# Routed experts in gathered blocks of 128 tokens, interleaved with window attention, on eight cores

### What is the reference?

```python
xn = layernorm(x)                      # x: 8 x 2048 x 1024, float32
x = x + attn(xn) + ffn(xn)

# attn: two branches of shifted window attention (windows 10 and 20, 8 heads each), then a feed-forward
xi = rmsnorm(xn @ down_w + down_b, norm1_w)                  # 1024 -> 512
xc = concat(branch(xi[:256]), branch(xi[256:])) @ up_w + up_b  # 512 -> 1024
y = xn + xc
attn = y + gelu(rmsnorm(y, norm2_w) @ ffn_w1 + b1) @ ffn_w2 + b2   # 1024 -> 2048 -> 1024

# ffn: 8 experts, each token uses the two with the highest logits
logits = silu(t @ rw1 + rb1) @ rw2 + rb2
w = softmax over the top 2 logits, 0 elsewhere
eh = silu(t @ ew1[e] + eb1[e])                               # 1024 -> 2048, for all 8 e
ffn = t + sum_e w[:, e] * (eh[e] @ ew2[e] + eb2[e])          # 2048 -> 1024
```

### Which lines change?

The router and the gates choose two experts per token as before. Now the 4096 (token, expert) pairs are given places in 39 blocks of 128 rows. The blocks stand in eight groups of 5, 7, 6, 5, 5, 4, 4 and 3; expert 0 has the first group, the others are ranked by their number of tokens on that core. An expert that needs more blocks than its group has takes unused blocks of other groups; a block whose expert isn't that of the block before loads its weights again (`reload`, whose index lies beyond the bounds, so that no rows move, where the expert stays the same). Places, token numbers and weight rows are worked out on the core with about a hundred small VectorE operations and two matmul sums. The normalised rows go to DRAM; each block gathers its 128 rows by an indirect DMA, transposes them, runs both layers, and stores its rows to DRAM. In the same loop the block carries one attention tile, in pieces between the matmuls. Layer one now streams 128 tokens for each weight piece. Weights for the next group come by indirect DMA while the group before runs (`ahead`), in eight pieces of 1024 KB as they land. Up projection, feed-forward and the sum of all terms come last; each token's two expert rows are gathered from DRAM there.

```diff
+CAPS = [5, 7, 6, 5, 5, 4, 4, 3]
+NP = sum(CAPS)
...
     @block.gpsimd
...
+        def gather(p):
+            if p >= 3:
+                e.wait_ge(t_ps, p - 2)
+            e.indirect_dma_start(XG[p % 3][:, :], None, xnd.ap(),
+                                 bass.IndirectOffsetOnAxis(ap=IDX[:, p: p + 1], axis=0),
+                                 bounds_check=rows_max, oob_is_err=False).then_inc(d_g[p % 3], 16)
+
+        def reload(p, layer):
+
+            b = GROUP[p] % 2
+            dst, src, s = (W1, "e1w", d_c1) if layer == 1 else (W2, "e2w", d_c2)
+            for h in range(2):
+                e.indirect_dma_start(dst[b][:, 8192 * h: 8192 * h + 8192], None, CN[src].ap(),
+                                     bass.IndirectOffsetOnAxis(
+                                         ap=CIX[:, NP * h + p: NP * h + p + 1], axis=0),
+                                     bounds_check=half_max, oob_is_err=False).then_inc(s[h], 16)
...
+        for p in range(NP):
+            g, i = GROUP[p], p - STARTS[GROUP[p]]
+            last = i == CAPS[g] - 1
+            units = [u for u in range(8)]
+            per = 3 if CAPS[g] == 3 else 2
+            mine = units[per * i: per * i + per]
+            if i == 0:
+
+                if g:
+                    e.wait_ge(l2_ps, p)
...
+            for u in mine[:1]:
+                ahead(g + 1, u)
+            if p + 3 < NP:
+                gather(p + 3)
+            if not last:
+                e.wait_ge(l1_ps, 16 * (p + 1))
+                reload(p + 1, 1)
...
+            for u in mine[1:]:
+                ahead(g + 1, u)
+            if not last:
+                e.wait_ge(l2_ps, p + 1)
+                reload(p + 1, 2)
...
     @block.tensor
...
+        for p in range(NP):
+            g, b = GROUP[p], GROUP[p] % 2
+            if first_of_group(p):
+                for q in range(4):
+                    e.wait_ge(d_w1[b][q], 16 * (g // 2 + 1))
+            if p == 0 or not first_of_group(p):
+                for h in range(2):
+                    e.wait_ge(d_c1[h], 16 * CHECKS[p])
+            e.wait_ge(xgt_s, p + 1)
+            for q in range(4):
+                n = 4 * p + q
+                if n >= 2:
+                    e.wait_ge(eh_s, 4 * (n - 1))
+                for mm in range(4):
+                    m = 4 * q + mm
+                    for k in range(8):
+                        i = e.matmul(bank(n % 2)[:, 128 * mm: 128 * mm + 128],
+                                     W1[b][:, 2048 * k + 128 * m: 2048 * k + 128 * m + 128],
+                                     XGT[:, 128 * k: 128 * k + 128], start=(k == 0), stop=(k == 7))
+                    i.then_inc(l1_ps, 1)
+                if q == 0 and p < NG:
+                    qkv(p)
+                if q == 2 and p < NG:
+                    scores(p)
...
+            for q in range(4):
+                e.wait_ge(eh_s, 16 * p + 4 * q + 4)
+                for k in range(4 * q, 4 * q + 4):
+                    for h2 in range(2):
+                        i = e.matmul(bank(2 + h2), EHT[:, 128 * k: 128 * k + 128],
+                                     W2[b][:, 1024 * k + 512 * h2: 1024 * k + 512 * h2 + 512],
+                                     start=(k == 0), stop=(k == 15))
+                if q == 3:
+                    i.then_inc(l2_ps, 1)
+                if q == 0 and 1 <= p <= NG:
+                    probs_t(p - 1)
+                if q == 1 and p + 1 < NP:
+                    block_t(p + 1)
+                if q == 2 and 1 <= p <= NG:
+                    values(p - 1)
+                if q == 3 and 1 <= p <= NG:
+                    project(p - 1)
...
     @block.vector
...
+        for p in range(NP):
+            if p:
+                out_copy(p - 1)
+            if p < NG:
+                qkv_copy(p)
+                softmax(p)
+            if p + 1 < NP:
+                rows_copy(p + 1)
+            if p < NG:
+                norm(p)
+        out_copy(NP - 1)
...
     @block.scalar
...
+        for p in range(NP):
+            if 2 <= p <= NG + 1:
+                projected(p - 2)
+            hidden(p)
+            if p < NG:
+                expo(p)
+            if 1 <= p <= NG:
+                probs(p - 1)
+                heads(p - 1)
+
+            e.wait_ge(set_s, 1)
+            then(e.activation(JUNK[0:1, 0:1], ONE[0:1, 0:1], AF.Silu))
```

More of the change, by code:

```diff
@@ new lines, in build_consts @@
+    put("rb2", np.asarray(inp["L0_ffn_rb2"], np.float32)[None, :])
+    put("eps", np.array([[1e-5, 1e-6]], np.float32))
+    put("part", np.arange(128, dtype=np.float32)[:, None])
+    put("kmask", (np.arange(128)[:, None] // 32 == np.arange(4)[None, :]).astype(np.float32))
+    put("ie", np.arange(8, dtype=np.float32)[None, :])
+    put("keyc", np.array([[1e6, -1, -2, -3, -4, -5, -6, -7]], np.float32))
+    put("capst", np.array([CAPS + STARTS], np.float32))
+    put("ioff", np.array([[q - STARTS[GROUP[q]] for q in range(NP)]], np.float32))
@@ L105 @@
[L105 to L112, removed]
+    bs[:, 160:240] = np.tile(am, (1, 8))
+    c["bs"] = bs
+    c["ub"] = np.ascontiguousarray(
+        np.broadcast_to(np.asarray(inp["L0_attn_up_b"], np.float32), (128, 1024)))
@@ new lines, with first_of_group @@
+TILES = []
+for _t in range(17):
+    for _br in range(2):
+        _tok = (5, 10)[_br] + 120 * _t
+        TILES.append((_br, 120, _tok, [(0, 120 if (_br == 0 or _t < 16) else 118, _tok)]))
+TILES.append((0, 10, None, [(0, 3, 2045), (5, 5, 0)]))
+TILES.append((1, 10, 0, [(0, 10, 0)]))
+NG = len(TILES)
+UPC = [int(v) for v in np.cumsum([2 * len(t[3]) for t in TILES])]
+def first_of_group(p):
+    return p == 0 or GROUP[p] != GROUP[p - 1]
+CHECKS = [int(v) for v in np.cumsum([1 if (p == 0 or not first_of_group(p)) else 0 for p in range(NP)])]
@@ new lines, in build_nc @@
+    buf = [o, o + 65536]
+    o += 131072
+    expert_base = o
+    W1, W2 = [None, None], [None, None]
+    for b in range(2):
+        W1[b], n = at(f"W1_{b}", [128, 16384], BF16, buf[b])
+        W2[b], n = at(f"W2_{b}", [128, 16384], BF16, n)
+    XG = [None] * 3
+    for i in range(3):
+        XG[i], o = at(f"XG{i}", [128, 1024], BF16, o)
+    XGT, o = at("XGT", [128, 1024], BF16, o)
+    EHT, o = at("EHT", [128, 2048], BF16, o)
+    YO = [None, None]
+    YO[0], o = at("YO0", [128, 1024], BF16, o)
@@ new lines, in _ @@
+        for c in range(2):
+            load_x(c)
+        e.dma_start(CB[:, :], CN["cb"].ap()).then_inc(d_cb, 16)
+        for c in range(2, 4):
+            load_x(c)
+        e.dma_start(CF[:, :], CN["cf"].ap()).then_inc(d_cf, 16)
+        for c in range(4, NTC):
+            load_x(c)
+        for c in range(NTC):
+            e.wait_ge(xt_s, c + 1)
+            e.dma_start(xnd.ap()[128 * c: 128 * c + 128, :],
+                        XT[:, 1024 * (c % 4): 1024 * (c % 4) + 1024]).then_inc(d_xnd[c % 4], 16)
@@ L342, in _ @@
+        for c in range(4):
+            load_xn(c)
+        for c in range(4):
+            load_xr(c)
+        for s in range(NNT):
+            if s < 3:
+                for c in range(4 * s + 4, 4 * s + 8):
+                    load_xn(c)
+                for c in range(4 * s + 4, 4 * s + 8):
+                    load_xr(c)
+            for t in range(4):
+                store_tile(4 * s + t)
+        for i in range(8):
+            e.wait_ge(d_out[i], 64)
     @block.gpsimd
     def _(e):
-        def load(dst, src, k, s):
-            e.dma_start(dst[:, :].rearrange("p (k m) -> p k m", k=k),
-                        CN[src].ap().rearrange("(k p) m -> p k m", p=128)).then_inc(s, 16)
@@ new lines, in _ @@
+        e.wait_ge(idx_s, 1)
+        for i in range(4):
+            e.wait_ge(d_xnd[i], 64)
+        for p in range(3):
+            gather(p)
+        e.wait_ge(wix_s, 1)
+        for q in range(4):
+            e.wait_ge(d_w1[0][q], 16)
+        reload(0, 1)
+        for q in range(4):
+            e.wait_ge(d_w2[0][q], 16)
+        reload(0, 2)
+        for p in range(NP):
[7 more added lines that the diff above has]
+                    e.wait_ge(l2_ps, p)
+                else:
+                    e.wait_ge(dn_ps, 16)
+                    e.wait_ge(lg_ps, NTC)
+                    e.wait_ge(bp_ps, 1)
+            for u in mine[:1]:
[5 more added lines that the diff above has]
+                reload(p + 1, 1)
+            if p == NP - 2:
+                e.wait_ge(up_in, UPC[-1])
+                e.wait_ge(pj_ps, 2 * NG)
+                e.dma_start(WUP[:, :], CN["uw"].ap()).then_inc(d_up, 16)
+            for u in mine[1:]:
[3 more added lines that the diff above has]
+                reload(p + 1, 2)
@@ new lines, in down, with router @@
+        def down(nt):
+            e.wait_ge(xf_s, 4 * nt + 4)
+            for m in range(4):
+                n = 4 * nt + m
+                if n >= 2:
+                    e.wait_ge(sq_s, n - 1)
+                for k in range(8):
+                    i = e.matmul(bank(4 + n % 2), WDOWN[:, 512 * k + 128 * m: 512 * k + 128 * m + 128],
```

(242 more changed lines are left out.)

1595 lines of the change are left out of this document (724 added, 871 removed).

### What did one profiled run look like?

How to read it: one execution, slowest core, us unless ns; L and a number is a source line. 1 busy time by engine, 2 the same in 40 slices (tenths; PEclk the granted TensorE clock), 3 DMA queues, 4 the chain that set the end, 5 groups by cost and what they waited for, 6 DMA issues and landing times.

```text
span 3103.7 us, 27970 instructions; the slowest of 8 cores (2829.1 to 3103.7 us)
## 1 busy us (share of the span) xinstructions
PE 2602.5 (84%) x11344; PEld 1118.8 (36%) x11344; DVE 547.2 (18%) x699; ACT 615.0 (20%) x999; POOL 61.6 (2%) x80
## 2 busy tenths in 40 slices
PE   1863242269798799999999999999999999999999
PEld 1321121124333344444444444444444444343333
DVE  5125546640410001000000010000000000000000
ACT  2422232312021111211112212111111111111212
POOL 0000000000001000000000000000000000000000
PEclk9976555579999999988888999888888888888888
DMA  6020000060003700600600420330060024003000
GB/s 139 14 43 0 1 1 1 1 109 1 1 1 49 114 1 2 107 1 0 109 1 0 68 41 1 46 64 0 1 109 1 0 42 67 1 0 68 28 34 34
DMA packets 65609, 100.78 MB, mean 32 GB/s; under 512 B 4819, under 2 KB 40148, under 8 KB 65484
## 3 DMA queue, kind: packets, MB, share of 16 engines
q0 software_dynamic: 58080, 80.78, 16.7%
q1 hardware_dynamic: 7404, 18.20, 1.8%
HBM read 171.36 MB, written 8.39 MB: 58 GB/s over the span
## 4 chain that ended last, share of the span: by engine, by line
PE 80%; DVE 7%; issue 5%; DMA 3%; ACT 2%; SPq 1%; another core or an unknown queue 1%; DVEq 0%; POOL 0%; ACTq 0%; POOLq 0%
PE PF L718 33%; PE PF L700 31%; PE PF L666 4%; PE PF L646 4%; PE PF L402 2%; DMA WE<-e2w 2%; DVE NEG L839 1%; DVE SUMS L848 1%; DVE E L852 1%; PE PBF L476 1%; PE PF L435 1%; PE PF L600 1%; DMA XST<-x 1%; DVE H L921 1%; SPq L324 1%
## 5 line engine op out<-in xcount | busy, mean ns | idle before, releaser
L718 PE MATMUL PF<-WE,EHS 128*128 128x512 bf16 x4096 | 1025.9, 418 | 53.4 <-ACT EHS L1129 30.0
L700 PE MATMUL PF<-XN,WE 128*128 128x512 bf16 x4096 | 1021.8, 419 | 13.3 <-DMA WE<-e1w 13.3
L1129 ACT ACTIVATE EHS<-PF,c_eb1c 128x512 bf16<-128x512 f32 x512 | 351.7, 687 | 1590.8 <-PE PF L700 1590.8
L718 PEld LDWEIGHTS PF<-WE,EHS 128*128 128x128 bf16 x4096 | 426.1, 105 | 644.6 <-issue 493.7
L700 PEld LDWEIGHTS PF<-XN,WE 128*128 128x128 bf16 x4096 | 431.2, 105 | 597.9 <-issue 443.8
L958 DVE SCALAR_TENSOR_TENSOR S<-PF,WTM,S 128x1024 bf16<-128x1024 f32 x128 | 164.3, 1284 | 1954.9 <-PE PF L718 1687.4
L476 PE MATMUL PBF<-c_idb,E 120*120 120x120 bf16 (+1 forms) x288 | 35.6, 302 | 198.6 <-DVE E L852 198.6
L646 PE MATMUL PF<-H,WF 128*128 128x512 bf16 x512 | 114.6, 386 | 12.7 <-DVE H L921 11.6
L666 PE MATMUL PF<-WF,MID 128*128 128x512 bf16 x512 | 116.0, 379 | 4.0 <-ACT MID L1111 4.0
L476 PEld LDWEIGHTS PBF<-c_idb,E 120*120 120x120 bf16 (+1 forms) x288 | 30.3, 207 | 203.9 <-issue 203.9
L389 PE MATMUL PBF<-c_idb,XNT 128*128 128x128 bf16 x128 | 16.2, 306 | 77.9 <-DVE XNT L755 77.9
(11 more groups left out here) (128 smaller groups left out, 872.5 us busy)
## 6 DMA issues: line engine op xcount, KB each, us to landing
WE<-e1w POOLq DMA_DIRECT2D x32, 1024.0 KB, 39.4
WE<-e2w POOLq DMA_DIRECT2D x32, 1024.0 KB, 21.9
XST<-x SPq DMA_DIRECT2D x16, 512.0 KB, 4.0
out<-OST SPq DMA_DIRECT2D x16, 512.0 KB, 2.6
WF<-f1w POOLq DMA_DIRECT2D x1, 4096.0 KB, 30.8
WF<-f2w POOLq DMA_DIRECT2D x1, 4096.0 KB, 52.1
WR<-r1w POOLq DMA_DIRECT2D x1, 2048.0 KB, 25.1
WDOWN<-dw POOLq DMA_DIRECT2D x1, 1024.0 KB, 34.1
```

Source lines behind the costliest of these rows:

```text
L700: i = e.matmul(bank(m % 2), WE13[sl][:, k, 128 * m: 128 * m + 128], XN3[:, k, 512 * nt: 512 * nt + 512], start=(k == 0), stop=(k == 7))
L718: i = e.matmul(pe[:, 512 * h2: 512 * h2 + 512], EHS3[:, k, 128 * tcl: 128 * tcl + 128], WE23[:, k, 512 * h2: 512 * h2 + 512], start=(k == ...
L1129: e.activation(EHS3[:, m, :], bank(m % 2), AF.Silu, bias=CS["eb1c"][:, 16 * ex + m: 16 * ex + m + 1]).then_inc(ehs_s, 1)
```

### How fast was the old version?

| | us |
|---|---|
| median of three executions | 2864.85 |
| span of the profiled execution, slowest core (core 1) | 3103.7 |
| span of core 5 in the same execution | 2829.1 |
| TensorE busy, core 1 | 2602.5 |
| ScalarE busy, core 1 | 615.0 |
| VectorE busy, core 1 | 547.2 |
| granted clock (share of full), cores 0 to 3 / 4 to 7, medians | 0.833 / 0.913 |

### What was predicted before the run?

The prediction took TensorE to bound the kernel, mostly in the expert stage. Front 195, blocks 775 and tail 320 us gave 1290, and some 20 for a reload made 1310 us, range 1220 to 1450.

### Faster or slower?

Run time went down by 52.1%.

The kernel after takes 1371.59 us (median of four executions, 1367.38 to 1375.31) against 2864.45 us before: a ratio of 0.4792 with a 95% interval of 0.478 to 0.4803. The profiled execution took 1367.38 us and its slowest core, core 3, spans 1365.8 us. The forecast was 1310 us, 1220 to 1450.

A forecast was written before the change was run, and what follows sets the result against it.

The forecast's parts named there:

- The mechanism: Expert stage: TensorE bounds it, three quarters of its work goes to experts with zero gate; attention now hides beside dense matmuls.
- the front: Start of the kernel: loading x and expert 0, router and logits, small operations, inversion and first gather, 195 us together.
- the blocks: Expert loop: 39 blocks at 20 us, three of them without attention, take 775 us.
- a reload that never came: Expert blocks: some 20 us for a core whose expert outgrows its group and reloads 16 MB in the open.
- tail: After the blocks: feed-forward and up matmuls 249 us, entry 35, gaps and last stores 35, together 320 us.
- Attention beside dense matmuls: Block loop: attention, 360 us before and bound by its chain through VectorE, hides; its pieces take about 2.3 us per block.
- The block: One block: layer one 8.4 us, layer two 6.9, transposes 0.5, attention about 2.3, with ScalarE waits 20 us.
- The wait for ScalarE: Each block: 1.5 to 2 us of waits, the Silu to Exp switch lying before the probabilities the next transposes need.
- the arrival of the rows: Front: x, 8 MB, loading together with expert 0's 16 MB of float32, taken as 110 us.
- The chain of small operations: Front: about a hundred small VectorE operations, the inversion and the first gather, 65 us.
- The prediction's rival: Several groups overflow, indirect weight loads run at a fifth of the rate: about 2900 us; slower by over 2%, chance 0.01.
- The last group: Expert loop: an expert's weights land in roughly 50 us, under the 60 us of the shortest group.

### Why was the prediction right, and which steps were off?

The forecast was 1310 us, 1220 to 1450, and 1371.6 was measured. The mechanism was right: the expert products are bound by TensorE and shrink with the rows, and attention hides beside them. The sum held because its largest terms were durations read from the trace. That it came within 62 us is in part luck: the front was 37 us too short and the pauses of one die weren't foreseen at all, while the blocks were priced 54 us too long and 20 us stood for a reload that never came. Against core 5, which isn't disturbed, and core 3, which is the slowest:

| | forecast, us | measured on core 5, us |
|---|---|---|
| rows, router, routing | 195 | 232 |
| 39 blocks with 36 attention tiles | 775 | 721 |
| tail | 320 | 325 |
| a core that loads weights again | 20 | none |
| sum | 1310 | 1278 |
| slowest core (core 3) beyond core 5 | not forecast | 88 (1366 - 1278) |

**The main cause is the rows that are no longer multiplied: 4992 in place of 16384.** This was said, and it is shown: the kernel before, with about a third of its expert products (5632 rows) and nothing else changed, took 1657.6 us. That is 1207 of the 1493 us between 2864.6 and 1371.6.

**Attention beside dense matmuls is the second cause.** The prediction put attention's 360 us of the kernel before, at a clock of 0.54, beside the blocks for about 4 us each. With attention taken out of the block loop, and no weight reloads in either, the kernel took 1159.4 instead of 1280.8 us, so 36 tiles cost 121 us there, 3.4 us each. Moved ahead of the blocks as a loop of its own, the same tiles took 470 us at a granted clock of 0.50 (1.2 GHz), 13.1 us each. In the block loop TensorE was busy for 649 of 721 us at a clock of 0.98, and most of attention's waits for VectorE and ScalarE fell under the experts' matmuls.

**The block was taken too long, by 1.7 us.** The prediction had 20 us per block (and 775 us for 39 of them, where 36 of 20 and three of 16 without attention make 768); core 5 shows 18.28. Layer one was priced by a burst of transposes at 66 ns each, 8.4 us; in a long run the 128-column matmuls, each with its own weight load, came every 56 ns, 7.15 us. The Trainium skill, "TensorE: Matmul & The Clock Gate", section "Back-to-back issue gap", gives for a sustained stream about 81 ns at 128 columns and about 131 ns at 512, and 56 and 216 ns only for the single gap. This trace shows the second pair as the sustained one, over 128 matmuls (56 ns) and over 16 (216 ns), and the measurement decides.

**The wait for ScalarE was named rightly.** The switch from Silu to Exp before the probabilities was taken as 1.5 to 2 us of waiting per block; TensorE waits 1.6 us there (53.0 us in 33 waits on core 5, before the transposes of the next block's rows). The table load itself is 1283 ns in the profile. The Trainium skill, "ScalarE: Activation LUTs", section "What ACT_TABLE_LOAD costs", gives 1283 ns too.

**The front was taken 37 us too short.** The step that failed took the arrival of the rows as the bound, 110 us. They arrived sooner, by about 64 us, but were done at 137 us: the chain there goes through TensorE and ScalarE in turn, with the eight transposes of a tile (1.02 us) and their copy (1.02 us) never side by side, as the program has one PSUM buffer for both, and the router's matmuls behind them. No run gave the tiles a second buffer, so what that is worth isn't shown. The chain of small operations that works out the places took 77 us for 65.

**The reload of an expert that outgrows its group never came.** Ahead of every block that doesn't open a group, the kernel issues indirect loads of the expert's weights for both layers, whose indices are all out of bounds unless the expert changes. Only an expert with more tokens than its group has places needs its weights again, and no core moved rows in these loads: all eight show the same packets and bytes, and leaving the loads out changed the bytes by 0.07 MB. The prediction's rival, indirect weight loads at a fifth of the rate and about 2900 us, didn't come either: TensorE waited on no core for the weights of a new group. What the reload loads cost was not what the prediction feared, but that they are issued at all. The 128 loads, with every index out of bounds, put 18432 tiny packets on the queue. On one die the cores then paused in layer one, 50 to 66 us in gaps between matmuls, with VectorE and ScalarE late as well, and spanned 1329 to 1366 us beside 1278 to 1285 on the other die. In the same execution the blocks of that die that open a group, which have no such loads, took 18.3 to 18.7 us and the others 19.1 to 23.6. Without the loads all cores spanned 1265 to 1279 us and the kernel took 1280.8 to 1292.8; with only those of layer two left out, the median time was 1290.8 us. So the term that the prediction left out is some 80 to 90 of 1372 us.

**The last group was taken as unbound by loads.** It has three blocks, while two weight sets of the feed-forward, 16 MB of float32, come in. On core 5 TensorE waited 17.4 us for reload loads queued behind them. Without those loads the time wasn't won: the blocks ended 15.5 us sooner, and then the last store and the first load of the tail took 13.5 and 9.0 us instead of 2.6 each, with the DMA engines busy all the while (a share of 1.01). They were the bound, and the wait only moved. The Trainium skill, "DMA: Bandwidth & Descriptors", section "Issuing engines are not separate DMA queues", says that transfers issued from scalar, sync or gpsimd end up on the same 16 engines and interleave there; by that rule a store on another queue has to slow down too, and this trace agrees (13.5 us for 256 KB, and 2.6 with the reload loads kept, behind which the store came only after the weights ahead of them had landed).

What stays open: how a burst of empty packets stops TensorE in mid-accumulation and makes a semaphore seem late, and why only one die shows it, the cores 0 to 3 in the kernel as changed and the cores 4 to 7 in the two runs with attention moved or left out. The layer-two loads weren't run alone or issued at another time, so it is open whether their moment or their number does the harm.

### What carries over to other kernels?

Price a restructured stage by long runs of the same matmul in the trace, then look for the engine switch that lies on each round; for work with a long dependent chain and few matmuls, the place beside a dense stream is worth more than its matmuls suggest (121 us here, for 360 in the kernel before and 470 in a loop of its own). A load that is "skipped" through out-of-bounds indices is not free: count its packets, and compare blocks with and without it in one trace. Leaving it out helped here (some 80 to 90 us); moving it or branching around it wasn't tried. When a wait for a transfer goes away, ask whether the DMA engines were idle during it; if not, the time comes back at the next transfer.

### What did the runs show of the hardware?

- An indirect load of 128 rows with every index out of bounds still issued 144 packets (18432 for 128 loads) and took GpSimd about 1.0 us each. The HBM line of the profile's page counts such loads in full: 740.21 MB read with them, 203.34 MB without, which is 4.19 MB for each of the 128, while the queue's bytes differ by 0.07 MB.
- With such loads issued at the start of a dense stretch, TensorE stopped between matmuls where it had no wait, for 1.2 us at most at a time and 50 to 76 us in all on a core, and on the cores of one die only: the cores 0 to 3 in one kernel, the cores 4 to 7 in two others.
- 128-column matmuls with a fresh 128x128 weight load each ran at 56 ns over 128 in a row, and 512-column ones, each with a load too, at 216 ns: a quarter of the columns took a quarter of the time within 2 ns, so next to nothing of the weight loads showed.
- With attention in a loop of its own, TensorE's granted clock was 0.50 through 470 us in which it was busy for 145 us, and 0.98 over the 622 us of blocks that followed, in which it was busy for 569.
